# A routed feed-forward kernel: the first two pairs of samples in another order, the last projection accumulated over parts

### Which function is being tuned?

```python
z = relu(hidden @ down_w[id] + down_b[id])                 # 256 -> 128
y = hidden + z @ up_w[id] + up_b[id]
h = (layernorm(y) * g[id] + b[id]) @ Wm + bm                # 256 -> 256
t = h.reshape(tokens * 8, 32)                               # 8 heads of 32
w = softmax(t @ expert_emb)                                 # 16 experts
topw, topi = top_k(w, 2)
eo = gelu(t @ W1[e] + b1[e]) @ W2[e] + b2[e]                # all 16 experts, 32 -> 128 -> 32
comb = sum over the two chosen experts of topw * eo
out = x + comb.reshape(tokens, 256) @ Wo + bo
```

### Which lines change?

The first blocks: the load of sample 2 is issued ahead of the stores of the first parts. The logits of sample 1 move from before block 0 into block 0, are copied by ScalarE to SBUF and read from there, and the transposition of sample 0's routes takes bank 0. VectorE does sample 2's rows (`residual` to `normalise`) ahead of the first `weight`. `down(3)` moves from block 6 to the end of block 3, `up(3)` from block 7 to block 6, `normalise(3)` from block 8 to block 7; some steps of `choose(1)` move. The first routing weights come in three groups of transfers (12 issues) where there were four (16). The end: the last half is not summed up by VectorE before its projection; its parts are projected one by one and accumulated in PSUM.

```diff
-FIRST_PAIR = (("down", 2), ("up", 2), ("turn", 2), ("heads0", 2), ("heads1", 2), ("logits", 2), ("down", 3), ("up", 3))
-BEFORE = {0: (1, 3), 1: (4, 5), 2: (6, 8), 3: (9, 11), 4: (11, 13), 5: (14, 19)}
-BEHIND = {0: (3, 4), 1: (5, 6), 2: (8, 9), 4: (13, 14)}
+FIRST_PAIR = (("down", 2), ("up", 2), ("turn", 2), ("heads0", 2), ("heads1", 2), ("logits", 2), ("up", 3), (None, None))
+BEFORE = {0: (1, 3), 1: (4, 5), 2: (6, 8), 3: (9, 11), 4: (11, 13), 5: (15, 19)}
+BEHIND = {0: (3, 4), 1: (5, 6), 2: (8, 9), 4: (13, 15)}
 FIRST = ((1, "down", 0), (1, "up", 0), (0, "down", 1), (1, "turn", 0), (0, "up", 1), (1, "heads0", 0), (0, "heads1", 0),
-         (1, "logits", 0), (0, "turn", 1), (1, "heads0", 1), (0, "heads1", 1), (0, "logits", 1))
+         (1, "logits", 0), (0, "turn", 1), (1, "heads0", 1), (0, "heads1", 1))
...
+            if k == 0:
+                use(0, ("logits", 1))
             if stage(p, g)[0]:
                 use(1, stage(p, g))
             if k == 0:
-                use(1, ("route", 0))
+                use(0, ("route", 0))
             if 0 <= k - 1 < LAST:
                 use(0, ("experts", k - 1, 0))
                 use(1, ("experts", k - 1, 1))
+            if k == 3:
+                use(0, ("down", 3))
             if g == 5 and real(p + 1):
                 use(0, ("route", p + 1))
...
-                for g in range(GROUPS):
+                for i, (g, end) in enumerate(((0, 1), (1, 2), (2, GROUPS))):
                     for a in range(HPT):
-                        first = a * EXPERTS + g * GE
-                        src = route_d[0, first:first + GE].rearrange("(b e) t -> b (e t)", b=1).to_broadcast([HD, COLS])
-                        sp.dma_start(wb[0][HD * a:HD * (a + 1), g], src).then_inc(wb_group[g], 16)
+                        first = a * EXPERTS
+                        src = route_d[0, first + g * GE:first + end * GE].rearrange("(b e) t -> b (e t)", b=1).to_broadcast([HD, (end - g) * COLS])
+                        sp.dma_start(wb[0][HD * a:HD * (a + 1), g:end].rearrange("p g t -> p (g t)"), src).then_inc(wb_group[i], 16)
...
+            load_sample(2)
             store_first_parts()
             load_parts(0, 0)
             load_parts(0, 1)
-            load_xT(2)
-            load_profile(2)
-            load_x(2)
             store_parts(1)
             store_route(0)
             load_first_wb()
...
-                pool.wait_ge(summed, SUMS * (CC * s + c + 1) - 1)
+                pool.wait_ge(summed, SUMS * (CC * s + c + 1) - (3 if CC * s + c == CC * SAMPLES - 1 else 1))
                 if s >= 2:
                     pool.wait_ge(single_filled[where[("project1", s - 2)]], filled[("project1", s - 2)])
                 nc.gpsimd.tensor_tensor(mixT[s % 2][:, c], total[:, 0:TOK], total[:, TOK:HALF], ALU.add).then_inc(summed, 1)
...
+            add_up_bias(2)
             for p in range(SAMPLES + 1):
                 for g in range(BLOCKS):
                     k = BLOCKS * p + g
                     name, s = stage(p, g)
-                    if name == "down":
+                    if name == "down" and s > 2:
                         add_up_bias(s)
+                    if k == 3:
+                        add_up_bias(3)
                     if name == "up":
                         inverse_deviation(s)
...
-                        if (k - 1) % GROUPS == GROUPS - 1:
+                        if (k - 1) % GROUPS == GROUPS - 1 or k - 1 == LAST - 2:
                             mix((k - 1) // BLOCKS, (k - 1) // GROUPS % CC)
 
...
+            def keep_logits_1():
+                b = where[("logits", 1)]
+                act.wait_ge(single_filled[b], filled[("logits", 1)])
+                nc.scalar.activation(logits_s[:], single[b][:, 0:T2 * HE], ACT.Identity).then_inc(single_drained[b], 1)
...
                             half_angle(stage(p, g - 1)[1])
                         if j == 1 and k == 0:
+                            keep_logits_1()
+                        if j == 1 and k == 1:
                             half_angle(1)
+                        if j == 1 and k == 4:
+                            rectify(3)
                         if j == 1 and name == "down":
                             rectify(s)
                         if j == 1 and name == "logits":
...
@@ -520,12 +541,18 @@
 
             def logit_differences(s):
                 b = where[("logits", s)]
-                dve.wait_ge(single_filled[b], filled[("logits", s)])
-                grouped = single[b][:, 0:T2 * HE].rearrange("p (g e) -> p g e", e=EXPERTS)
+                if s == 1:
+                    dve.wait_ge(single_drained[b], drained[("logits", s)])
+                    rows = logits_s
+                else:
+                    dve.wait_ge(single_filled[b], filled[("logits", s)])
+                    rows = single[b]
+                grouped = rows[:, 0:T2 * HE].rearrange("p (g e) -> p g e", e=EXPERTS)
                 nc.vector.tensor_reduce(lmax[:], grouped, AX_X, ALU.max).then_inc(lmax_ready, 1)
                 dve.wait_ge(lmax_ready, s + 1)
                 dst = ldiff[s % LRING][:].rearrange("p (g e) -> p g e", e=EXPERTS)
-                nc.vector.tensor_tensor(dst, grouped, wide(lmax), ALU.subtract).then_inc(single_drained[b], 1)
+                done = second_ldiff_ready if s == 1 else single_drained[b]
+                nc.vector.tensor_tensor(dst, grouped, wide(lmax), ALU.subtract).then_inc(done, 1)
...
-                if h == 0:
-                    dve.wait_ge(summed, SUMS * (CC * SAMPLES - 1) + SUMS - 3)
-                dve.wait_ge(single_drained[h], drained[("experts", LAST - 1, h)])
-                before = total if h == 0 else last_total[0]
-                if h == 1:
-                    dve.wait_ge(last_summed, 1)
-                nc.vector.tensor_tensor(last_total[h][:], before[:], wout[:, GROUPS - 1, h * HALF:(h + 1) * HALF], ALU.add).then_inc(last_summed, 1)
-
             def finish_last():
                 s = SAMPLES - 1
-                dve.wait_ge(last_summed, 2)
-                for t in range(T2):
-                    nc.vector.tensor_tensor(mixT[s % 2][:, 1, t * P:(t + 1) * P], last_total[1][:, t * P:(t + 1) * P],
-                                            last_total[1][:, TOK + t * P:TOK + (t + 1) * P], ALU.add).then_inc(last_mixed, 1)
+                dve.wait_ge(single_drained[1], drained[("experts", LAST - 1, 1)])
+                for t in range(T2):
+                    at = HALF + t * P
+                    nc.vector.tensor_tensor(last_pair[:, t * P:(t + 1) * P], wout[:, GROUPS - 1, at:at + P],
+                                            wout[:, GROUPS - 1, at + TOK:at + TOK + P], ALU.add).then_inc(last_paired, 1)
...
-            logit_differences(1)
-            choose(1, 0, 1)
             for p in range(SAMPLES + 1):
                 for g in range(BLOCKS):
                     k = BLOCKS * p + g
                     name, s = stage(p, g)
+                    if k == 0:
+                        keep_route(0)
+                        logit_differences(1)
+                        choose(1, 0, 2)
                     if k == 1:
-                        keep_route(0)
+                        residual(2)
+                        statistics(2)
+                        aggregate(2)
+                        choose(1, 2, 4)
+                        normalise(2)
+                    if k == 2:
+                        choose(1, 4, 6)
                     if g == 6 and real(p + 1):
                         keep_route(p + 1)
                     if g == 6 and real(p + 2):
                         choose(p + 2, 0, 1)
-                    if k == 2:
-                        normalise(2)
-                    if k == BLOCKS:
-                        normalise(3)
-                    if p >= 1 and g == 7 and real(p + 3):
+                    if g == 7 and real(p + 3):
                         normalise(p + 3)
-                    if g in BEFORE and real(p + 1):
+                    if g in BEFORE and real(p + 1) and k > 1:
                         choose(p + 1, *BEFORE[g])
-                    if name == "up":
+                    if name == "up" and s > 2:
                         residual(s)
                         statistics(s)
                         aggregate(s)
...
-                            weight(k - 1, h)
-                            if k == LAST:
-                                sum_last(h)
+                        weight(k - 1, 0)
+                        weight(k - 1, 1)
             finish_last()
 
...
-            def project_last(c):
-                for t in range(T2):
-                    if c == 1:
-                        pe.wait_ge(last_mixed, t + 1)
-                    last = nc.tensor.matmul(last_project[t], mixT[(SAMPLES - 1) % 2][:, c, t * P:(t + 1) * P], wo_s[:, c],
-                                            start=(c == 0), stop=(c == 1))
-                    if c == 1:
+            def project_last(rows, c, start=False, stop=False):
```

(66 more changed lines are left out.)

### What did one profiled run look like?

One profiled execution on the slowest core, in us unless ns is written; L12 is line 12 of the kernel. 1 busy time (PEld: TensorE's weight loads), 2 busy tenths in 40 slices (PEclk: granted clock), 3 DMA queues, 4 the chain that ended last, 5 costly groups with the idle time before them and its releaser, 6 DMA issues.

```text
span 668.0 us, 14893 instructions
## 1 busy us (share of the span) xinstructions
PE 631.3 (94%) x5728; PEld 404.2 (61%) x5728; DVE 539.2 (81%) x1072; ACT 555.1 (83%) x569; POOL 399.8 (60%) x387
## 2 busy tenths in 40 slices
PE   4769899999999999999999999999999999999996
PEld 2645566566666666666666666666666666555553
DVE  1868789789898988989898888989888898777334
ACT  1376879888988989898989898888898989898993
POOL 2214656575756667566666756676675757465553
PEclk9788999999999999999999999999999999999998
DMA  8559697887959596795949598695949577592920
GB/s 201 136 172 227 149 227 162 203 211 177 216 148 213 152 222 165 185 224 137 227 138 220 153 212 208 142 231 133 228 138 220 143 162 166 143 209 73 224 46 32
DMA packets 39928, 116.46 MB, mean 174 GB/s; under 512 B 5810, under 2 KB 26674, under 8 KB 35762
## 3 DMA queue, kind: packets, MB, share of 16 engines
q1 hardware_dynamic: 39858, 115.52, 73.1%
HBM read 100.82 MB, written 14.68 MB: 173 GB/s over the span
## 4 chain that ended last, share of the span: by engine, by line
PE 84%; DVE 10%; ACT 2%; issue 2%; DMA 2%; SPq 0%; DVEq 0%
PE psum L816 36%; PE psum L825 32%; PE psum L791 4%; DVE wout L633 4%; PE psum L759 4%; PE psum L737 2%; PE psum L729 2%; ACT hid L455 2%; PE psum L773 2%; PE psum L750 1%; PE psum L782 1%; DVE yn L504 1%; DVE prob L588 1%; DMA pf<-in_prof 1%; DMA route_scratch<-routeT 1%
## 5 line engine op out<-in xcount | busy, mean ns | idle before, releaser
L455 ACT ACTIVATE hid<-psum,b_s 128x1024 f32<-128x1024 f32 x512 | 533.7, 1117 | 78.1 <-PE psum L816 78.1
L373 POOL TENSOR_TENSOR total<-total,wout 128x512 f32<-128x512 f32 x190 | 244.9, 1289 | 135.6 <-DVE wout L633 119.9
L816 PE MATMUL psum<-parts,w_s 128*128 128x512 f32 x1024 | 315.8, 430 | 3.9 <-ACT hid L455 3.9
L633 DVE SCALAR_TENSOR_TENSOR wout<-psum,b_s,wb 128x256 f32<-128x256 f32 x512 | 221.0, 479 | 74.7 <-PE psum L825 69.2
L825 PE MATMUL psum<-hid,w_s 128*32 128x256 f32 x4096 | 249.4, 384 | 0.9 <-DVE ldiff L528 0.9
L816 PEld LDWEIGHTS psum<-parts,w_s 128*128 128x128 f32 x1024 | 181.2, 190 | 84.9 <-issue 45.2
L825 PEld LDWEIGHTS psum<-hid,w_s 128*32 128x32 f32 x4096 | 119.5, 110 | 115.6 <-ACT hid L455 30.3
L368 POOL TENSOR_TENSOR total<-wout 128x512 f32<-128x512 f32 x32 | 41.1, 1285 | 49.0 <-DVE wout L633 49.0
L759 PE MATMUL psum<-ynT,wm_s 128*128 128x256 f32 x128 | 35.8, 409 | 2.8 <-DVE ldiff L528 1.6
L504 DVE TENSOR_SCALAR yn<-y,mv,rstd 128x256 f32<-128x256 f32 x32 | 35.1, 1136 | 1.1 <-POOL rstd L346 1.1
L355 POOL TENSOR_TENSOR lo<-hT,hi 128x256 fp32r<-128x256 f32 x32 | 23.8, 765 | 14.7 <-ACT hi L427 14.2
(11 more groups left out here) (56 smaller groups left out, 402.2 us busy)
## 6 DMA issues: line engine op xcount, KB each, us to landing
wb<-route_scratch SPq DMA_DIRECT2D x124, 512.0 KB, 8.6
parts<-parts_scratch SPq DMA_DIRECT2D x64, 256.0 KB, 7.3
xT<-in_xt SPq DMA_DIRECT2D x16, 256.0 KB, 12.3
pf<-in_prof SPq DMA_DIRECT2D x16, 256.0 KB, 11.4
xin<-in_x SPq DMA_DIRECT2D x16, 256.0 KB, 12.5
parts_scratch<-hi SPq DMA_DIRECT2D x32, 128.0 KB
parts_scratch<-lo SPq DMA_DIRECT2D x32, 128.0 KB
out_rows<-fin SPq DMA_DIRECT2D x15, 256.0 KB, 7.4
```

The costliest lines, as they stand in the source:

```text
L373: nc.gpsimd.tensor_tensor(total[:], total[:], wout[:, g, h * HALF:(h + 1) * HALF], ALU.add).then_inc(summed, 1)
L455: nc.scalar.activation(hid[k % 2][:, j], hidden_banks(n), ACT.Gelu, bias=b1_s[:, e:e + 1]).then_inc(gelu_done, 1)
L633: last = nc.vector.scalar_tensor_tensor(out=wout[:, g, at:at + TOK], in0=single[h][:, j * TOK:(j + 1) * TOK], scalar=b2_s[:, e:e + 1], in1 ...
L816: last = nc.tensor.matmul(hidden_banks(n)[:, cols], w1_s[:, e], parts[c][:, cols], start=True, stop=True)
```

### How long did it take before?

| | before |
|---|---|
| median of 3 runs | 670.63 us (669.15 to 671.22) |
| profiled execution, its time / its span | 669.82 us / 668.0 us |
| busy in the span: PE, ACT, DVE, POOL | 631.3, 555.1, 539.2, 399.8 us |
| PE busy in 0 to 40 us | 24.58 us |
| PE busy in 40 to 50, 50 to 60, 60 to 70 us | 6.97, 8.80, 9.39 us |
| PE busy in 100 to 200 us | 98.13 us |
| PE busy in 655 to 668 us, granted clock | 7.67 us, 0.82 |
| DMA in 49 to 64 us | 217 GB/s, queue q1 at 100.7% of 16 engines |

### What was predicted before the run?

The prediction took TensorE to bound the kernel almost everywhere, so only the two ends could change. With 3.9 us lost at the start and 0.5 us gained at the end, it forecast 3.4 us slower: 674.0 us, between 668.0 and 677.5 us.

### Faster or slower?

Slower: a run takes 0.94% more time than it did.

| | before | after |
|---|---|---|
| median, all runs beside each other | 669.80 us (669.15 to 671.22, 5 runs) | 675.27 us (674.57 to 677.76, 5 runs) |
| ratio to before, 95% interval | | 1.0094 (1.0076 to 1.0112) |
| profiled execution: its time / its span | 669.82 / 668.0 us | 675.27 / 673.5 us |

The change makes the kernel 0.94% slower, about 5.5 us, clear of its uncertainty. The spans of the profiled executions differ by the same 5.5 us, so the two traces can be laid beside each other.

The account below looks back on a forecast made before the run.

Parts of the forecast that it names:

- The stop at sample 2's rows: Start, before sample 2's turn: TensorE's 4.2 us wait for rows made behind the first weighting is removed.
- The route of sample 0: Start: bound as before by VectorE and TensorE's work ahead of it; nothing expected to change.
- The late profile: End of block 3: TensorE arrives near 56.5 us, waits about 10 us for sample 3's profile, until 67 us.
- What comes back behind the wait: After the wait, up to 90.37 us before: 2.6 us of stalls absorbed, down stage already done; 3.9 us lost.
- The long middle: Block 8's expert matmuls to the last ones: no change counted, as TensorE bounds the kernel almost everywhere.
- The end: Kernel's end: two VectorE sums leave the chain, three more projection pairs enter; the 2.77 us wait becomes work, 0.5 us gained.
- The strongest way to the other side: Start: sample 3's data land before TensorE arrives; 4.2, 2.6 and 0.5 us gained, about 663.5 us; faster by over 0.3%: 0.17.

### Why was the prediction right, and where its terms were off?

The main cause of the loss is one wait: the change puts the down stage of sample 3 ahead of hidden layers that were ready, in the program order of TensorE, while that sample's profile (the weights chosen by its id) was still in the DMA queue behind the routing weights. TensorE stood 8.57 us for it and then worked at half clock, which took 3.0 us more than at full clock. With this stage put back in block 6, its up stage and normalising with it, and all else left changed, the kernel took 663.81 us in place of 675.27; with only the order of the loads exchanged, 664.47 us. With the stage moved early alone in the kernel before, it took 679.24 us against 669.81.

The prediction named this cause and forecast 674.0 us, 3.4 us slower than before; measured are 675.27 us, 5.5 us or 0.94% slower. The mechanism was right, and several of its terms were off in opposite directions, so that the number is closer than they are. Term by term:

- **The stop at sample 2's rows.** TensorE waited 4.2 us to transpose the normalised rows of sample 2, and the prediction took that wait as removed whole. After the change the rows were ready early (VectorE made them at 43.86 us, ahead of the first weighting), but the transposition also needs the PSUM bank that the first weighting reads, and TensorE still waited 2.26 us for that weighting. The stop was shortened by 2.0 us, not by 4.2. The trace before had it too: the first weighting ended at 49.56 us and the rows at 51.14, so with the weighting where it was, earlier rows could take at most 1.6 us off the wait.
- **The route of sample 0.** Its transposition was expected to come no earlier; it came 2.1 us earlier (at 36.87 us, before at 38.98). Before, TensorE's down stage of sample 2 stood ahead of it and had waited 1.9 us, until that sample's profile landed at 37.1 us; now sample 2 is loaded before the first parts are stored. These two misses cancel: the third block of expert matmuls ended at 56.45 us, where 56.5 was forecast. That agreement is luck.
- **The late profile.** Forecast: landing at 67 us, a wait of 10 us. Measured: landing at 64.93 us, a wait of 8.57 us. Before, the 256 KB were the second transfer, issued at 56.1 us, and landed at 68.8 us, not at the 68.2 that the prediction read from the start of the first. After, they were issued 5.5 us earlier and landed 3.9 us earlier, as they took 14.3 us instead of 12.7. The forecast had put the landing about 1 us earlier, for the four fewer issues. Those saved 1.3 us (6.49 us against 7.82), and the first routing weights were issued 4.1 us earlier (39.49 us against 43.60), with the route. Of the 4.2 MB issued ahead, a good part had moved by the time of the profile's issue: 2.35 MB passed from 39.5 to 50.6 us, and 3.26 MB more until the landing. Only the 130.5 KB transfer holds the columns that the down stage reads; it landed 1.6 us sooner, at 63.4 us, but the stage waits for both. No run tries the shorter wait. The Trainium skill says in "DMA: Bandwidth & Descriptors", section "Two DMAs through the same engine are not ordered", that descriptors within one queue of one DMA engine start in order; the runs agree, with 14.3 us to landing when 4.2 MB of routing weights were issued ahead and 6.5 us when it was 2.1 MB.
- **What comes back behind the wait.** The prediction let 2.6 us of later stalls be absorbed by the long wait and gave 3.9 us lost at the expert matmuls of block 8. Measured are 5.1 us. The earlier landing should have made the loss smaller; the clock made it larger. Behind the wait the down stage took 2.05 us (about 1 us was counted, 1.02 at full clock), six hidden matmuls 3.12 us instead of 1.66 and four of the heads 1.55 instead of 1.02: 3.0 us in all, and the sum had nothing for it. The granted clock was 0.51 from 60 to 70 us, the lower of two levels, 1.2 GHz. The Trainium skill, "TensorE: Matmul & The Clock Gate", section "Part 1: The HAM clock gate", describes it as the state that TensorE falls back to after idleness. By that rule a long stop is paid for a second time, in slow work; the trace agrees for the stops of 8.57 us here and 9.24 us with the stage moved alone.
- **The long middle.** Taken as unchanged; it took 1.1 us more (569.4 us against 568.3 from block 8's expert matmuls to the last ones). Part of it is visible: VectorE waited 1.7 us until 117 us for the second half's weights of sample 1, and TensorE 1.5 us behind it; before, the same kind of TensorE's wait was at most 0.5 us. These weights took 17.1 us to land in both kernels, but they were issued 7.8 us behind the start of block 7's expert matmuls (98.41 against 90.63 us), before 5.2 us (90.76 against 85.52). With the loads exchanged it was 7.6 us and TensorE's wait 1.2 us, though the big wait was gone; with the stage put back it was 5.0 us and the wait 0.2 us. So the later issue goes with the early place of the stage and not with the big wait. With the stage moved alone it was 7.8 us too, but these weights landed in 15.9 us and VectorE did not wait for them. What delays the issue stays open.
- **The end.** 0.5 us forecast, 1.0 us measured between the two traces, and neither is the worth of the new end. Before, four projections ran at half clock behind a wait of 2.77 us, in 2.07 us; with the down stage moved alone, the same old end at full clock did them in 1.13 us, and its whole tail was 4.37 us, against 4.32 us of the new one. At equal clock the wait turned into projections gains 0.05 us. All three traced kernels with the new end kept full clock there, and one of the two with the old end; whether the new end is what keeps it is not shown.

The strongest way to the other side, sample 3's data landing before TensorE comes, was put at 663.5 us. It did not happen in the changed kernel; with the loads of sample 3 issued ahead of the second half's weights it was made to happen, and gave 664.47 us. The terms of that sum (4.2, 2.6 and 0.5 us) were not measured one by one, and by the above the first and the last are smaller.

### What carries over to other kernels?

A stage moved earlier in an in-order program is worth moving only if its data are there. Before the move, take the landing time of its last transfer from the trace (issue plus time to landing) and ask how many bytes lie ahead of it in the queue and have not yet moved: a transfer that nobody waits for can take 12 to 15 us, and the profile doesn't complain until somebody comes early. The same queue order that was right for the old place is wrong for the new one, so a stage and its load are moved together. And a rise of several microseconds at one end can hide gains of the same change: here the rest of the change was worth 6.0 us, covered by one part that cost 11.5. Before a gain is read from two traces at one place, the granted clock there is compared: at the end of this kernel 1.0 us between two traces was 0.05 us at equal clock.

### What did the runs show of the hardware?

- A long stop of TensorE cost more than its length: after stops of 8.57 and 9.24 us the next six hidden matmuls took 3.12 us each time, against 1.66 us, with 2.05 us for a down stage (1.02 us at full clock).
- After a shorter stop it differed between executions: behind the same wait of 2.77 us at the end, four projections took 2.07 us in one trace (granted clock 0.50) and 1.13 us in another (1.00).
- The time to landing of one 256 KB transfer went from 6.5 us to 14.3 us with nothing changed but whether 2.1 MB were issued behind it or ahead of it.
- The profiled executions of nearly the same instructions differ in the clock of the filling stretch: 0.70 to 1.00 from 50 to 60 us over the five kernels. A single profile of this stretch is uncertain by 1 to 2 us: the expert matmuls at its start took 1.93 us in one trace and 3.61 us in another.
